# Rotary attention layers: input turned by one product, token shift by buffer position, carried keys scaled on VectorE

## The diff under test

The input of an item is turned whole by one transpose. The shift of the second 64 features is made when VectorE copies them from PSUM: they land one column further right in `xs`, which is 129 columns wide, and column 0 is taken from the last column of the other `xs` buffer, times a factor that is 0 where the sequence begins and 1 elsewhere. The other 64 features are copied by a third instruction. The copy of the carried keys moves from ScalarE, where it stood before the exponentials, to VectorE, where it stands between the softmax sums and the transpose of the probabilities. It also waits for the scores of the item before.

```diff
--- before.py
+++ after.py
@@ -1973,7 +1973,7 @@
     W, SCALE = 2 * W32, 8.0
     with ExitStack() as ctx:
         k = Kit(nc, ctx, "D_")
-        xs = k.sb("xs", [P, 2, P])
+        xs = k.sb("xs", [P, 2, P + 1])
         qT = k.sb("qT", [P, HP, P])
         kT = k.sb("kT", [P, 2, HP, W32 + P])
         v = k.sb("v", [P, 4, INNER])
@@ -2087,11 +2087,7 @@
                 if l:
                     pe.wait_ge(f_sb, upto(items.index((l - 1, i))))
                 bank_read(pe, "x", t)
-                x = bank("x", t)
-                nc.tensor.transpose(x[0:64, 0:P], R[:, i, 0:64], const["ident"][:, :])
-                nc.tensor.matmul(x[64:128, 0:P], R[:, i, 64:D], tab["shift"][:, 0, :], start=True, stop=False)
-                nc.tensor.matmul(x[64:128, 0:1], R[:, tile[max(t - 1, 0)], 64:D], tab["last"][:, i:i + 1],
-                                 start=False, stop=True).then_inc(x_T, 1)
+                nc.tensor.transpose(bank("x", t)[:, 0:P], R[:, i, :], const["ident"][:, :]).then_inc(x_T, 1)
 
             def qk_chunk(t, c):
                 if c == 0:
@@ -2099,7 +2095,7 @@
                     pe.wait_ge(x_s, upto(t))
                 before = (t, c - 2) if c >= 2 else (t - 1, c + 2)
                 pe.wait_ge(rotated, upto(before[0], 4, before[1] - 3))
-                nc.tensor.matmul(pj[:, c % 2, :], xs[:, t % 2, :], here[t].wqk[:, c * 512:(c + 1) * 512],
+                nc.tensor.matmul(pj[:, c % 2, :], xs[:, t % 2, 0:P], here[t].wqk[:, c * 512:(c + 1) * 512],
                                  start=True, stop=True).then_inc(projected, 1)
 
             def qk_features(t, c):
@@ -2156,7 +2152,7 @@
                 if t < 3:
                     pe.wait_ge(v_sb, upto(t - 1, 2))
                 for c in range(2):
-                    nc.tensor.matmul(pO[:, c, :], xs[:, t % 2, :], here[t].wv[:, c * 512:(c + 1) * 512],
+                    nc.tensor.matmul(pO[:, c, :], xs[:, t % 2, 0:P], here[t].wv[:, c * 512:(c + 1) * 512],
                                      start=True, stop=True).then_inc(v_ps, 1)
 
             def project(t):
@@ -2294,11 +2290,6 @@
                 nc.scalar.copy(oT[:, :, :].rearrange("p h q -> p (h q)"),
                                pO[:, :, :].rearrange("p a b -> p (a b)")).then_inc(o_sb, 1)
 
-            def next_keys(t):
-                act.wait_ge(t_sb, upto(t, 4))
-                nc.scalar.activation(kT[:, (t + 1) % 2, :, 0:W32], kT[:, t % 2, :, P:P + W32], ACT.Copy,
-                                     scale=tab["kfac"][:, 0:1]).then_inc(k_next, 1)
-
             def v_copy(t, c):
                 act.wait_ge(v_ps, upto(t, 2, c - 1))
                 nc.scalar.copy(v[:, t % 4, c * 512:(c + 1) * 512], pO[:, c, :]).then_inc(v_sb, 1)
@@ -2338,7 +2329,6 @@
                 if has(t - 3, n_items):
                     ln_root(t - 3)
                 if has(t - 1, n_items):
-                    next_keys(t - 1)
                     probabilities(t - 1)
                 if has(t - 2, n_items):
                     o_copy(t - 2)
@@ -2353,6 +2343,7 @@
         @block.vector
         def _(dve):
             nc.vector.memset(kT[:, 0, :, 0:W32], 0.0)
+            nc.vector.memset(xs[64:P, 1, P:P + 1], 0.0)
             nc.vector.memset(hT[64:128, NJ2 - 1, :], 0.0)
             dve.drain()
             nc.vector.memset(hT[ONE_ROW:ONE_ROW + 1, NJ2 - 1, :], 1.0)
@@ -2360,7 +2351,10 @@
             def x_copy(t):
                 dve.wait_ge(x_T, upto(t))
                 dve.wait_ge(v_ps, upto(t - 2, 2))
-                nc.vector.tensor_copy(xs[:, t % 2, :], bank("x", t)[:, 0:P]).then_inc(x_s, 1)
+                nc.vector.tensor_copy(xs[64:P, t % 2, 1:P + 1], bank("x", t)[64:P, 0:P])
+                nc.vector.tensor_scalar(xs[64:P, t % 2, 0:1], xs[64:P, (t - 1) % 2, P:P + 1],
+                                        tab["last"][64:P, tile[t]:tile[t] + 1], None, ALU.mult)
+                nc.vector.tensor_copy(xs[0:64, t % 2, 0:P], bank("x", t)[0:64, 0:P]).then_inc(x_s, 1)
 
             def rotate(t, c):
                 if c == 0:
@@ -2427,6 +2421,13 @@
                 dve.wait_ge(pool_banded, upto(t - 1))
                 nc.vector.transpose(pT[:, :, :, :].rearrange("p h a b -> p (h a b)"), pn[:, :]).then_inc(p_T, 1)
 
+            def next_keys(t):
+
+                dve.wait_ge(t_sb, upto(t, 4))
+                dve.wait_ge(scored, upto(t - 1))
+                nc.vector.tensor_scalar(kT[:, (t + 1) % 2, :, 0:W32], kT[:, t % 2, :, P:P + W32], tab["kfac"][:, 0:1], None,
+                                        ALU.mult).then_inc(k_next, 1)
+
             def attention_sum(t):
                 dve.wait_ge(y_ps, upto(t))
                 dve.wait_ge(s_ps, upto(t - 3))
@@ -2444,6 +2445,7 @@
                     norm_rows(t - 4)
                 if has(t - 2, n_items):
                     softmax(t - 2)
+                    next_keys(t - 2)
                     turn_probabilities(t - 2)
                 if has(t - 3, n_items):
                     attention_sum(t - 3)
@@ -2601,8 +2603,7 @@
     pick = np.zeros((P, P))
     pick[np.where(p < HALF, p, W32 + p % W32), p] = 1.0
     pick[HALF:] = pick[0:HALF]
-    last = np.zeros((P, NTD))
-    last[P - 1] = inner[0]
+    last = np.array(inner)
 
     shift = np.zeros((P, 3, P))
     shift[p[:-1], 0, p[1:]] = 1.0
```

## The program it belongs to

```python
def shift_tokens(t):
    a, s = jnp.split(t, 2, -1)
    s = jnp.pad(s, ((0, 0), (1, 0), (0, 0)))[:, :-1]   # second half of the features: from the token before
    return jnp.concatenate([a, s], -1)

def attn_layer(x, Wqkv, qs, ksc, Wo):
    q, k, v = jnp.split(x @ Wqkv, 3, -1)               # 16 heads of 64
    q = l2norm(q) * qs
    k = l2norm(k) * ksc
    q = q * cos * scale + rotate_half(q) * sin * scale
    k = k * cos / scale + rotate_half(k) * sin / scale
    out = local_attention(q, k, v)                     # windows of 32, each also sees the window before
    return out @ Wo

for i in range(6):
    x = attn_layer(shift_tokens(x), ...) + x
    x = ffn_layer(shift_tokens(x), ...) + x
```

## Baseline

| what | before |
|---|---|
| median time, us | 1838.1 |
| time of the profiled execution, us | 1836.15 |
| span of its slowest core (core 1), us | 1834.4 |
| TensorE busy, whole span | 88% |
| VectorE busy, whole span | 77% |
| ScalarE busy, whole span | 78% |
| GpSimd busy, whole span | 32% |
| rotary stage, 1225 to 1790 us: TensorE, VectorE, ScalarE, GpSimd busy, us of 565 | 532.4, 454.8, 489.4, 431.5 |
| granted TensorE clock in that stretch, share of full speed | 0.98 |

### Its profile

The page is one execution under the profiler, slowest core; times in us unless marked ns, Lnnn a source line. Parts: engine busy times, 40 slices in busy tenths (PEclk is TensorE's granted clock), DMA queues, the critical chain, the costliest instruction groups (busy, mean ns, idle before and its releaser), DMA issues. The chain is left out here.

```text
span 1834.4 us, 53767 instructions; the slowest of 8 cores (1820.9 to 1834.4 us)
## 1 busy us (share of the span) xinstructions
PE 1615.7 (88%) x22173; PEld 1002.5 (55%) x22173; DVE 1412.3 (77%) x2270; ACT 1429.1 (78%) x2655; POOL 590.3 (32%) x844
## 2 busy tenths in 40 slices
PE   4699999999999995888896699657999999999995
PEld 2233333333333333667775578534677776777775
DVE  6899999999999965777753355347788887888883
ACT  3499999999999984667664267535898998999996
POOL 1000000000000000222222300037687786877771
PEclk8799999999999996899999799869999999999998
DMA  4400010010000005000002200010100101110000
GB/s 108 147 2 2 2 37 2 2 37 2 2 2 2 2 2 131 23 2 3 2 3 56 70 5 7 6 44 27 25 28 14 40 25 40 25 40 25 2 3 8
DMA packets 62243, 45.95 MB, mean 25 GB/s; under 512 B 27172, under 2 KB 57320, under 8 KB 61232
## 3 DMA queue, kind: packets, MB, share of 16 engines
q1 hardware_dynamic: 60416, 41.73, 8.3%
q10 hardware_dynamic: 1584, 0.79, 0.2%
HBM read 34.31 MB, written 8.19 MB: 23 GB/s over the span
## 5 line engine op out<-in xcount | busy, mean ns | idle before, releaser
L896 DVE TENSOR_REDUCE fa_mxb<-fa_pM 128x2 f32<-128x1024 f32 x512 | 587.9, 1218 | 23.1 <-PE fa_pM L767 22.9
L884 ACT ACTIVATE fa_pexp<-fa_pS 128x512 f32<-128x512 f32 x1024 | 546.4, 596 | 38.3 <-PE fa_pS L809 20.3
L823 PE MATMUL fa_pO<-fa_pexp,A_vst 128*32 128x256 f32 x4096 | 330.2, 392 | 7.0 <-ACT fa_oS L873 5.4
L809 PE MATMUL fa_pS<-A_qst,A_kst 51*128 51x256 bf16 x2048 | 274.8, 275 | 2.6 <-ACT A_qst L861 2.3
L767 PE MATMUL fa_pM<-A_kst,A_qst 51*128 51x512 bf16 x1024 | 251.7, 390 | 20.4 <-DVE fa_mxb L896 8.2
L809 PEld LDWEIGHTS fa_pS<-A_qst,A_kst 51*128 51x128 bf16 x2048 | 94.1, 95 | 228.0 <-ACT fa_pexp L884 186.4
L706 POOL CAST fa_mpart<-fa_mx 128x8 bf16<-128x8 f32 x32 | 6.3, 198 | 573.0 <-DVE fa_mx L900 573.0
L2476 POOL TENSOR_TENSOR D_qc<-D_qc,D_qs 128x256 f32<-128x256 f32 x256 | 178.0, 728 | 4.2 <-DVE D_ss L2376 4.0
L823 PEld LDWEIGHTS fa_pO<-fa_pexp,A_vst 128*32 128x32 f32 x4096 | 83.3, 108 | 133.6 <-issue 77.9
L2102 PE MATMUL D_pj<-D_wqk,D_xs 128*128 128x512 f32 x256 | 140.8, 638 | 7.6 <-DVE D_xs L2363 3.0
L2511 POOL TENSOR_TENSOR D_qn<-D_qc,D_rn 128x512 f32<-128x512 f32 x128 | 129.4, 1042 | 0.2 <-POOL D_qc L2476 0.2
(11 more groups left out here) (298 smaller groups left out, 3226.8 us busy)
## 6 DMA issues: line engine op xcount, KB each, us to landing
D_wqk<-L_ffn_Wqkv SPq DMA_DIRECT2D x6, 1024.0 KB, 6.2
stack_parts<-A_parts SPq DMA_DIRECT2D x24, 192.0 KB, 3.1
D_wv<-L_ffn_Wqkv SPq DMA_DIRECT2D x6, 512.0 KB, 6.7
D_wo<-L_ffn_Wo SPq DMA_DIRECT2D x6, 512.0 KB, 3.9
A_qst<-stack_parts SPq DMA_DIRECT2D x12, 192.0 KB
A_kst<-stack_parts SPq DMA_DIRECT2D x12, 192.0 KB
D_w<-L_ffn_W SPq DMA_DIRECT2D x6, 341.0 KB
stack_parts<-A_parts SPq DMA_DIRECT2D x24, 64.0 KB, 1.8
```

The lines of the kernel that those rows point to most:

```text
L809: last = nc.tensor.matmul(score_bank(i)[:, half * QS:(half + 1) * QS], kst[rows, par, j // 2, keys], qst[rows, par, j // 2, q0:q0 + QS], s ...
L823: last = nc.tensor.matmul(pO[32 * j:32 * j + 32, to], vst[:, n // NQ % 2, 2 * kt + half, j, :], pe_[:, kt % 2, j, cols], start=(kt == 0 an ...
L884: nc.scalar.activation(pe_[:, kt % 2, j, :], score_bank(place["scores", n, kt, j]), ACT.Exp, scale=float(HD0) ** -0.5).then_inc(e_sb, 1)
L896: nc.vector.tensor_reduce(mxb[:, n % 2, qt, 2 * jj:2 * jj + 2, kb], pair_bank(i), AX.X, ALU.max).then_inc(max_sb, 1)
```

## Timing with the edit

The edit cost 1.3% of the run time.

| | before | after |
|---|---|---|
| median time, us | 1841.06 (10 runs) | 1865.45 (12 runs) |
| ratio of the runs compared | | 1.0128, 95% interval 1.0107 to 1.0149 |
| core 1: first to last maximum of the rotary stage, us | 545.4 | 572.2 |
| the same, median of the eight cores, us | 540.0 | 565.6 |
| period of an undisturbed item, us | 17.19 | 17.97 |

A forecast was written before the change was run, and what follows sets the result against it. No engine alone but a loop through VectorE, TensorE and ScalarE was taken to bound the rotary stage. 0.35 us times 31 items, about 11 us, less 1 us at layer starts, made 1838 + 10 = 1848 us, range 1835 to 1859.

The forecast's parts named there:

- The loop through VectorE: Rotary stage, 32 items at about 17.5 us: scores, VectorE's unbroken run, TensorE's turn of the rows and ScalarE's work bound it.
- the term for the three operations: VectorE's run: one input copy becomes three operations, adding 0.20 us and 0.15 us, 0.35 us per item, about 11 us over 31.
- halving the partitions: VectorE's input copy: it holds VectorE for 0.20 us, and half the partitions should not shorten it.
- TensorE's and ScalarE's savings: Ahead of the wait for the rows: TensorE's 0.4 us per item and ScalarE's key copy go, mostly lengthening that wait.
- The strongest way to the other side: Rotary stage: TensorE's order and ScalarE's total hold the loop, 0.4 us per item comes through, three operations hide; about 1826 us.
- The key copy on VectorE: Between softmax sums and transpose: an estimated 0.35 us, free, as VectorE idles 2.0 us per item for the probabilities.
- The return at layer starts: Layer starts, where the input itself is awaited: the shorter product returns an estimated 1 us in all.

## Afterwards

### Why the prediction fell short: the loop was right, the three operations were priced at less than half

**The loop through VectorE was read rightly.** The prediction said that no engine alone bounds the rotary stage, but a loop: scores, VectorE's unbroken run from the maximum to the normalised rows, TensorE's turn of these rows, ScalarE's unbroken work, scores. From the maximum to the softmax sum behind the rows, VectorE's run grew by 0.78 us (4.90 to 5.68 us), and so did the period of an item (17.19 to 17.97 us). With the input copy of the kernel before split into the three operations, and nothing else of the change, the period was 17.97 us; with all of the change but these three it was 17.19 us.

**The main cause of the loss is that one input copy on VectorE became three operations**, which add 0.78 us to an undisturbed item. The stage lost 25.6 us in the median core. Put alone into the kernel before, the three cost 19.9 us of stage time; taken out of the changed kernel, they gave back 24.4 us (565.6 to 541.2). Thirty periods times 0.78 us, 23.4 us, lie between the two. In total time the three alone measured a ratio of 1.0072, some 13 us, in an interval from 1.0027 to 1.0118, so the total is too noisy to say how much of the 23.5 us they are.

**The step that failed is the term for the three operations.** It said 0.35 us an item: one more copy that holds VectorE for 0.20 us, since the old copy held it for that long, and 0.15 us for the one-column product. From the start of the difference of scores and maximum to the start of the rotation it was 1.34 us before and 2.11 us after, 0.77 us more. The prediction took the old copy's overlap with its neighbours over to the new operations, and halving the partitions was indeed no gain, as it had said (0.30 and 0.28 us for 64 partitions, 0.28 us for 128). But the overlap went. The old copy let the rotation start 0.08 us before its own end; in the changed kernel each of the three, and the rotation behind them, starts 0.01 to 0.04 us after the end of the one before.

**What took the overlap is the start at partition 64.** With the three operations on all 128 partitions the gaps between starts were 0.20, 0.12 and 0.20 us and the period 17.51 us. On partitions 0 to 63, with the very shapes of the change, they were the same and the period 17.50 us. In the changed kernel, where the first copy and the one-column product start at partition 64 and the second copy at 0, they are 0.32, 0.22 and 0.32 us, and the difference ahead of them also runs out first: 1.25 us from its start to the copy's, where it was 1.14 us. So of 0.78 us some 0.32 us are the price of two more operations, which the 0.35 us had right, and 0.46 us that of the changing start partition, which the prediction had not seen. The Trainium skill, in "VectorE: DVE Perf Modes", section "Two Vector instructions with no wait between them", states as a model that an instruction is held until all earlier Vector instructions are finished when its input from a memory, or its output into one, starts in another quadrant of 32 partitions than the last access of that kind. By that rule all four starts are held in the changed kernel: the first copy and the second because they read the PSUM at another start partition than the instruction that last read it, the column product, although it starts at the same partition as the copy ahead of it, because the SBUF was last read at partition 0, and the rotation because its table lies at partition 0 and the column product had last read the SBUF at partition 64. The trace agrees, with its 1.25 us behind the difference and its gaps of 0.32, 0.22 and 0.32 us. It also agrees where the column product was moved ahead of the maximum: then the same rotation behind the same copy started 0.21 us after it, no longer 0.32 us.

**TensorE's and ScalarE's savings came to nothing in an item, as said.** The prediction held that TensorE's shorter input work and ScalarE's missing key copy would only lengthen waits. TensorE's wait for the normalised rows grew from 16.9 to 45.0 us in all, and where VectorE's run was left as before, it was 0.89 us an item instead of 0.63 us, with the period still at 17.19 us. The strongest way to the other side, in which the saving comes through, the three operations hide and the time is 1826 us, is excluded: the three operations did not hide, and with the saving in place and the single input copy kept, the ratio was 1.0019 (0.9971 to 1.0068), and 1826 us would be 0.993.

**The key copy on VectorE was free, as said.** It takes 0.30 us there, estimated at 0.35 us, in time in which VectorE waits for the probabilities; 1.8 us of that wait are left behind it. With the key copy moved and a single input copy, the period is 17.19 us.

**The return at layer starts is not shown.** The prediction credited 1 us in all for items in which the input itself is awaited. VectorE's wait for the turned input did go: it was 0.3 us on four cores and 0.6 to 2.6 us on the others before, and none after. But no run shows that this shortened the stage; the median core lost 25.6 us in it, 2.2 us more than thirty times 0.78 us.

**What stays open** is the part of the loss that is not 0.78 us an item. In a few items TensorE stands idle inside the score products with nothing that released it. The waits of TensorE on core 2, 1250 to 1830 us, in the kernel before and, in the second fence, in the changed one:

```profile
PE D_pS L2129 <- issue: 4.1, 5, 1.7
```

```profile
PE D_pS L2125 <- issue: 8.6, 7, 1.9
```

The items with the long periods are these. In the kernels with three products on TensorE they are mainly the 8th, 16th and 23rd period, in those with one product the 11th to 13th, 21st and 22nd, with few exceptions on all eight cores. Such a period is 18.2 to 19.8 us long, and the three operations add less than 0.78 us to it: with them alone in the kernel before, the 8th, 16th and 23rd grew by 0.46, 0.09 and 0.74 us (medians of the cores). That is one reason for the 19.9 us there in place of 23.4 us. That kernel had 5.3 us of the idle gaps on core 2, and its stage was 5.7 us shorter than that of the changed kernel at the same period. So some microseconds of the measured loss are due to where these gaps fall and how long they are.

The traces point to the supply of instructions to TensorE. In the kernel before, the changed one and the two with the three operations alone and left out, every such gap of over 0.15 us, on every core, ends 2.2 to 3.3 us after a transfer began on the DMA queue that the profile lists as q8, instruction. Such a transfer begins about every 9 us there, so by an estimate a moment picked at random would lie so in one case of eight. The gaps of a kernel also end at the same few products in the order of its program, with few exceptions on all eight cores. No run changed that supply, so this cause is not shown by an experiment.

### What to carry to other kernels

Before an operation on one engine is split in order to spare another, look up in the timeline whether the engine that gets the extra instructions is in the unbroken part of the loop: there each adds its slot to every period (0.78 us in all here), while the spared work on the other engine, an estimated 0.4 us, became a longer wait. Price small VectorE instructions by the distance between the starts of neighbours. Take the full duration, as it was paid here, and not the overlapped one where an instruction reads or writes a memory at another start partition than the instruction that accessed it last; here that also caught the rotation, whose own start partition and that of the copy ahead of it were both 0 (0.32 us and not 0.21 us). What must start elsewhere belongs where the engine idles anyway: moving the one-column product ahead of the maximum gave back 0.36 us of the 0.78 us with the same instructions.

### What the runs showed of the hardware

- Three short VectorE operations (0.28, 0.20 and 0.28 us) that start at partition 0 hold the engine for 0.52 us in all, on 128 or on 64 partitions. With the first two at partition 64 and the third at 0 it is 0.86 us.
- An instruction at partition 64 also delays one that does not follow it directly: the rotation at partition 0, behind a copy to partition 0, starts 0.32 us after that copy when the column product at partition 64 stands ahead of both, and 0.21 us after it when it doesn't.
- Copies from PSUM of 128 columns take 0.28 us on 128 partitions and 0.27 to 0.30 us on 64.
- Idle gaps of 0.2 to 2.6 us inside the score products on TensorE each end 2.2 to 3.3 us after the start of a transfer on the queue for instructions, on all eight cores of four kernels.
